# Macaron block on one core: turning the second block's x by DMA, moving statistics, loading a table first

## Chip, cores, metric

One core of a Trainium2 chip. The metric is the device time in microseconds of one execution; three executions of the kernel before took 483.12 to 486.16 us, with their median at 485.2 us.

## What is computed

Input x is (8, 256, 512) float32; the weights w_gate and w_up are (1376, 512), w_down is (512, 1376), each with only the values -s, 0 and s.

```python
def ffn(x):                      # on the rows of 512
    xf = x / 128.0
    inter = silu(xf @ w_gate.T) * (xf @ w_up.T)
    q = trunc(clip(inter * 128, -128, 127)).astype(int8)
    return trunc(clip((q @ w_down.T) * 128, -128, 127)).astype(int8)

x = x + 0.5 * ffn(layernorm(x))
x = x + attn(layernorm(x))       # attn(y) = y + softmax(q q^T / 16) q, over 256 channels, per position
x = x + 0.5 * ffn(layernorm(x))
```

In the attention, q is x with the 8 batches as the sequence, for each of 512 positions.

## The kernel before, in words

x is held in SBUF as 16 tiles of 128 rows (x_res). Both feed-forward parts go over 4 blocks of 4 tiles (512 rows): blocks 0 to 3 in the first part (f = 0), 4 to 7 in the second (f = 1). The attention lies between, from about 227 to 275 us. A block's work for TensorE is 11 units (1376 = 10 x 128 + 96 columns of gate and up), and then 44 down products (4 row tiles x 11, L516).

A unit (gate_up, L466) is 16 products of 128x512: gate and up, each with the high part of x (t_xhi, float32) and with the low part (t_xlo, float16, against half-precision copies of the weights made by GpSimd, L1400). Unit i uses PSUM banks i % 2 of gate and up, so a bank is wanted back two units later (L491). Behind a unit, engines hand on: ScalarE's silu (L720), VectorE's product gate x up (L1025), ScalarE's sign (L727), VectorE's doubling (L1016), two ScalarE copies to int8 and to bf16 (L733, L742). The down products of row tile 0 wait for each unit's last copy (L515).

Each next block's x has to be normalised on VectorE (statistics L926, aggregates L933, GpSimd's reciprocal root L1382 and L1385, apply L948 into xn), turned so that the 512 columns lie on partitions, and split into high (ScalarE) and low (VectorE) parts. There are two ways to turn it. In f = 0, TensorE transposes the 16 128x128 pieces of xn into PSUM (turn_x, L428) between a block's last unit and its down products; ScalarE copies the high part (L703), VectorE the rest (L971). In f = 1 (flips, L267), SP issues 16 DMAs of 64 KB (move_x, L351) that carry quarters of xn into stage slots (x_quarters), and VectorE transposes 32x32 pieces of these back into xn (flip, L979) in units 7 to 10; ScalarE's and VectorE's copies (L711, L986) follow from SBUF.

Block 0 also prepares the weights: SP loads rows of gate, up and down into the stage slots, x tiles first and the second block's 1 MB of x after the sixth weight pair (L322); TensorE turns them (L404, two or three slots a unit, two units ahead), ScalarE keeps their signs (L694), VectorE takes the scales (L1008, L1011), GpSimd casts halves. The last two down slots are turned and kept in units 9 and 10. Block 0's down products wait until all 33 slots are kept (L510). In f = 0's later blocks the weights are loaded again (load_again, L329) into stage slots 6 to 16 and checked against the signs (L811, L1054).

The order of work on each engine is the order of the code; every engine takes its instructions in that order and waits on semaphores. The SP queue carries all DMAs. ScalarE's automatic table loads come ahead of the first function that needs one.

Of the kernel before, what the change touches and what calls it, by code (L numbers as in the profile page):

```python
# [119 lines left out]
def macaron(nc, x, w_gate, w_up, w_down, out):  # L120
# [29 lines left out]
    with ExitStack() as ctx:  # L150
# [13 lines left out]
        x_quarters = stage[:, SLOTS - ST:SLOTS, :].rearrange("p s (a f) -> p s a f", a=4)  # L164
# [102 lines left out]
        def flips(m, f):  # L267

            return m.ternary and f == 1
# [32 lines left out]
        def sync_program(m, sp):  # L302
# [13 lines left out]
            for i in range(IT):  # L316
# [5 lines left out]
                if i == IT // 2:  # L322
                    load_x(1)
# [22 lines left out]
            def move_x(blk):  # L346

                sp.wait_ge(s.ln_done, ST * (blk + 1))
                for a in range(4):
                    for c in range(4):  # L350
                        sp.dma_start(x_quarters[32 * c:32 * c + 32, :, a, :],  # L351
                                     xn[32 * a:32 * a + 32, :, P * c:P * c + P]).then_inc(s.x_moved, 16)

            if m.ternary:
                for kind in range(3):
                    for i in range(IT):
                        load_again(kind, i)
# [7 lines left out]
            with sp.Fori(0, NB - 1) as j:  # L365
                if m.ternary:
                    move_x(NB + j + 1)
# [13 lines left out]
        def tensor_program(m, pe):  # L381
# [125 lines left out]
            def down(f, blk, first):  # L507
# [14 lines left out]
                if flips(m, f):  # L522
                    for st in range(2):
                        pe.wait_ge(s.down_copied, ST * (blk - 1) + st + 1)
# [3 lines left out]
                    for st in range(2, ST):  # L528
                        pe.wait_ge(s.down_copied, ST * (blk - 1) + st + 1)
# [37 lines left out]
            def ffn_block(f, j, first, last):  # L567
# [8 lines left out]
                else:  # L576
                    if not flips(m, f):
# [103 lines left out]
        def scalar_program(m, act):  # L681
# [18 lines left out]
            def keep_x(blk, st, n=None):  # L700

                act.wait_ge(s.turned_x, ST * blk + (st if n is None else n) + 1)
# [3 lines left out]
            def keep_flipped_x(f, j, k):  # L706

                if k == 0:
                    act.wait_ge(s.up_ready, (NB * f + j + 1) * IT)
                    act.wait_ge(s.x_flipped, ST * (j + 1))  # L710
# [118 lines left out]
            def ffn_block(f, j, first, last):  # L829
                blk = NB * f + j  # L830
                for i in range(IT):
# [11 lines left out]
                    if flips(m, f) and i == IT - 1:  # L843
# [10 lines left out]
                if not flips(m, f):  # L854
# [39 lines left out]
            if m.ternary:  # L894
                keep_weights(0)
# [24 lines left out]
        def vector_program(m, dve):  # L920
# [19 lines left out]
            def ln_apply(blk, st, tile, n=None, part=None):  # L940
# [3 lines left out]
                if m.ternary and not isinstance(blk, int) or m.ternary and blk >= NB:  # L944
# [30 lines left out]
            def flip(f, j, st):  # L975

                if st == 0:
                    dve.wait_ge(s.x_moved, 256 * (j + 1))
                nc.vector.transpose(xn[:, :, P * st:P * st + P].rearrange("p k (a t) -> p a k t", a=4),  # L979
                                    x_quarters[:, st, :, :].rearrange("p a (r k) -> p a k r", k=KC)  # L980
# [8 lines left out]

            def two_tiles_ahead(f, j, i):  # L990

                blk = NB * f + j + 1
                for st in range(2):
                    if i in (1, 2):
# [63 lines left out]
            def ffn_block(f, j, first, last):  # L1058
                blk = NB * f + j
                stats_at, apply_at = (3, 8) if first else (0, 6)  # L1060
                for i in range(IT - 1 if last else IT):
# [4 lines left out]
                    if flips(m, f) and not last:  # L1066
                        if i in (1, 2):
                            ln_stats_made(f, blk + 1, 2 * i - 1)
                        elif i >= IT - ST:
# [472 lines left out]
```

## Time and profile before

| | us |
|---|---|
| median of three runs | 485.2 |
| profiled execution, its own time | 483.8 |
| its span in the trace | 481.7 |
| TensorE busy | 465.0 |
| ScalarE busy | 346.1 |
| VectorE busy | 321.4 |
| GpSimd busy | 69.7 |

The profile is of one execution. Start times count from the start of its span; a line of a timeline gives start, duration, engine, line of the kernel, operation, output<-input, shapes, count, and in brackets how long the engine stood idle before and what ended that. Durations of instructions that follow each other overlap somewhat, so distances between starts are used where a chain is added up.

### The profile page before, as it was taken

What the parts mean: (1) busy time and instruction counts of PE and PEld (TensorE: products, weight loads), DVE (VectorE), ACT (ScalarE), POOL (GpSimd) and SP (SyncE); (2) the same over time, 40 slices, a digit from 0 to 9 for tenths busy, and PEclk for the clock granted to TensorE, in tenths of its full rate; (3) what the DMA queues carried; (4) which work ended last, traced back from release to release, by engine and by line L of the source; (5) the groups of instructions that cost most, each with busy time, mean ns of one, the idle gap of its engine ahead of it and who ended that gap; (6) DMA issues with size and microseconds to landing.
All of it is one profiled execution on the core that took longest, in us unless ns stands there. A gap on an engine that the chain in (4) does not pass through costs nothing.

```text
span 481.7 us, 7687 instructions
## 1 busy us (share of the span) xinstructions
PE 465.0 (97%) x2386; PEld 295.1 (61%) x2394; DVE 321.4 (67%) x678; ACT 346.1 (72%) x652; POOL 69.7 (14%) x136
## 2 busy tenths in 40 slices
PE   7999999999999999999899899999999999999994
PEld 4666655665665655654899666646655666555652
DVE  6456657778687857668798975477657664763334
ACT  3798777788688878796466546586668766876674
POOL 4332710500041001121121101000200020000000
PEclk9999999999999999999999999999999999999999
DMA  8992340322032300000000001202120202020002
GB/s 290 357 325 83 84 152 24 83 70 62 3 85 65 82 0 1 1 1 1 1 0 2 1 1 38 50 0 88 27 63 0 87 18 70 0 87 1 1 1 93
DMA packets 29381, 28.89 MB, mean 60 GB/s; under 512 B 3232, under 2 KB 19872, under 8 KB 29344
## 3 DMA queue, kind: packets, MB, share of 16 engines
q1 hardware_dynamic: 29344, 28.45, 19.4%
q8 instruction: 17, 0.28, 0.2%
q14 instruction: 20, 0.16, 0.1%
HBM read 21.10 MB, written 4.19 MB: 53 GB/s over the span
## 4 chain that ended last, share of the span: by engine, by line
PE 81%; DVE 6%; ACT 6%; issue 3%; SPq 2%; POOL 1%; DMA 0%; ACTq 0%; DVEq 0%; POOLq 0%
PE bank L499 58%; PE bank L516 11%; PE bank L590 3%; PE bank L638 2%; SPq L351 2%; PE bank L428 2%; PE bank L404 1%; DVE doubled L1016 1%; PE bank L584 1%; PE bank L615 1%; PE bank L628 1%; ACT inter L752 1%; ACT ints L733 1%; ACT signs L727 1%; ACT signs L754 1%
## 5 line engine op out<-in xcount | busy, mean ns | idle before, releaser
L1016 DVE SCALAR_TENSOR_TENSOR doubled<-signs,inter 128x512 int16<-128x512 int8 (+1 forms) x116 | 80.7, 696 | 62.6 <-ACT signs L727 41.0
L1025 DVE SCALAR_TENSOR_TENSOR inter<-bank,up_scale,inter 128x512 f32<-128x512 f32 (+1 forms) x86 | 64.1, 746 | 65.3 <-PE bank L499 57.7
L499 PE MATMUL bank<-t_xhi,t_wgate 128*128 128x512 f32 (+1 forms) x348 | 103.4, 418 | 0.9 <-ACT t_xhi L703 0.9
L720 ACT ACTIVATE inter<-bank,silu_scale 128x512 f32<-128x512 f32 (+1 forms) x88 | 60.5, 687 | 58.7 <-PE bank L499 55.7
L499 PE MATMUL bank<-t_xhi,t_wup 128*128 128x512 f32 (+1 forms) x348 | 98.1, 403 | 0.0
L499 PE MATMUL bank<-t_xlo,t_hgate 128*128 128x512 f16 (+1 forms) x348 | 89.7, 380 | 0.1
L499 PE MATMUL bank<-t_xlo,t_hup 128*128 128x512 f16 (+1 forms) x348 | 89.4, 379 | 0.0
L733 ACT ACTIVATE ints<-doubled 128x512 int8<-128x512 int16 (+1 forms) x116 | 72.7, 627 | 10.5 <-DVE doubled L1016 10.4
L499 PEld LDWEIGHTS bank<-t_xhi,t_wgate 128*128 128x128 f32 (+1 forms) x348 | 63.9, 186 | 18.3 <-ACT t_xhi L703 1.1
L499 PEld LDWEIGHTS bank<-t_xhi,t_wup 128*128 128x128 f32 (+1 forms) x348 | 64.5, 186 | 16.7
L727 ACT ACTIVATE signs<-inter 128x512 int8<-128x512 f32 (+1 forms) x86 | 53.3, 620 | 19.9 <-DVE inter L1025 19.6
L499 PEld LDWEIGHTS bank<-t_xlo,t_hup 128*128 128x128 f16 (+1 forms) x348 | 34.2, 100 | 40.5 <-issue 1.4
L516 PE MATMUL bank<-t_wdown,stage 128*128 128x512 bf16 (+1 forms) x258 | 56.9, 379 | 1.0 <-ACT stage L742 0.6
L499 PEld LDWEIGHTS bank<-t_xlo,t_hgate 128*128 128x128 f16 (+1 forms) x348 | 31.3, 100 | 41.8 <-issue 11.2
L742 ACT ACTIVATE stage<-ints 128x512 bf16<-128x512 int8 (+1 forms) x86 | 54.2, 630 | 2.7
L516 PEld LDWEIGHTS bank<-t_wdown,stage 128*128 128x128 bf16 (+1 forms) x264 | 25.4, 98 | 31.7 <-ACT stage L742 1.4
L1382 POOL TENSOR_TENSOR ln_ve<-ln_mv,eps 128x1 f32<-128x1 f32 (+1 forms) x21 | 7.9, 377 | 167.9 <-DVE ln_mv L933 160.2
L752 ACT ACTIVATE inter<-bank,down_scale 128x512 f32<-128x512 f32 x30 | 20.3, 676 | 5.8 <-PE bank L516 5.8
L1054 DVE SCALAR_TENSOR_TENSOR t_sign<-t_sign,scale_col,stage 128x512 int8<-128x512 int8 x33 | 24.2, 734 | 0.0
L1046 DVE SCALAR_TENSOR_TENSOR x_res<-ints,x_res 128x512 int8 (+1 forms) x30 | 20.7, 689 | 4.2 <-ACT ints L733 4.0
L926 DVE BATCH_NORM_STATS2 ln_st<-x_res 128x6 f32 (+1 forms) x28 | 18.6, 681 | 3.7 <-DMA x_res<-in_L_attn_x_dram 3.6
L811 ACT ACTIVATE t_sign<-stage 128x512 int8<-128x512 bf16 x33 | 20.3, 614 | 0.0
(105 smaller groups left out, 483.1 us busy)
## 6 DMA issues: line engine op xcount, KB each, us to landing
stage<-in_L_ffn_w_gate_dram SPq DMA_DIRECT2D x20, 256.0 KB, 6.0
stage<-in_L_ffn_w_up_dram SPq DMA_DIRECT2D x20, 256.0 KB, 4.1
stage<-in_L_ffn_w_down_dram SPq DMA_DIRECT2D x20, 256.0 KB, 4.5
out_dram<-x_res SPq DMA_DIRECT2D x15, 256.0 KB, 2.0
x_res<-in_L_attn_x_dram SPq DMA_DIRECT2D x3, 1024.0 KB, 9.3
stage<-xn SPq DMA_DIRECT2D x48, 64.0 KB, 2.0
x_res<-in_L_attn_x_dram SPq DMA_DIRECT2D x4, 256.0 KB, 3.4
stage<-in_L_ffn_w_gate_dram SPq DMA_DIRECT2D x2, 192.0 KB, 6.1
```

The source lines that it names most:

```text
L499: last = nc.tensor.matmul(to[0:isz[i], 0, :], w[:, k, P * i:P * i + isz[i]], m.xt[part][:, k, :], start=(opens and k == 0), stop=(closes a ...
L516: product = nc.tensor.matmul(bank[DOWN_BANK + st][:, 0, :], m.q[0:isz[i], i, P * st:P * st + P], m.wd[0:isz[i], i, :], start=(i == 0), sto ...
L720: nc.scalar.activation(inter[0:n, i % 2, :], bank[GATE_BANK + i % 2][0:n, 0, :], ACT.Silu, scale=silu_scale[0:n, i:i + 1] if m.ternary els ...
L727: nc.scalar.activation(signs[0:isz[i], i % 2, :], inter[0:isz[i], i % 2, :], ACT.Sign).then_inc(s.sign_done, 1)
L733: nc.scalar.activation(ints[0:n, p, :], doubled[0:n, p, :], ACT.Copy, scale=0.499).then_inc(s.int_ready, 1)
L742: nc.scalar.activation(m.q[0:isz[i], i, :], ints[0:isz[i], i % 2, :], ACT.Copy).then_inc(s.q_ready, 1)
L752: nc.scalar.activation(inter[:, p, :], y, ACT.Identity, scale=down_scale[:, 0:1] if m.ternary else 2 * ACT_SCALE)
L811: nc.scalar.activation(m.sign[:, i % 2, :], stage_upper[:, CHECK0 + i, :], ACT.Sign).then_inc(s.sign_ready, 1)
L1016: nc.vector.scalar_tensor_tensor(doubled[0:n, p, :], signs[0:n, p, :], -0.5, inter[0:n, p, :], ALU.mult, ALU.add).then_inc(s.doubled, 1)
L1025: nc.vector.scalar_tensor_tensor(inter[0:n, i % 2, :], bank[UP_BANK + i % 2][0:n, 0, :], up_scale[0:n, i:i + 1] if m.ternary else 2.0, int ...
L1046: nc.vector.scalar_tensor_tensor(x_res[:, tile, :], ints[:, p:p + 1, :], 0.5, x_res[:, tile, :], ALU.mult, ALU.add).then_inc(s.block_done, 1)
L1054: nc.vector.scalar_tensor_tensor(sign, sign, scale_col[:, bass.ds(slot, 1)], stage[:, CHECK0 + i, :], ALU.mult, ALU.not_equal, accum_out=v ...
```

## The change

The second block's x (block 1) is turned in the way of f = 1: flips holds for the first block too, block 0 has no turn_x behind it, and counters of turned and moved blocks are shifted. Its quarters go into stage slots 13 to 16 (the up weights of units 2 to 5), so SP's move waits for those, for their scales, and for the normalised tiles; reloads into these slots and GpSimd's clearing wait for the transposes. Block 1's x is loaded after the third weight pair, its statistics begin at unit 2, the apply comes in units 4 and 5, the four transposes in units 8 and 9, before and behind the doubling. GpSimd's roots go between the casts of units 5, 6 and 7. In f = 1, all four statistics stand in front of the block's first product, the apply comes in units 1 and 2, and the transposes in units 7 to 9. ScalarE loads the silu's table before anything else.

```diff
@@ -164 +164,2 @@
-        x_quarters = stage[:, SLOTS - ST:SLOTS, :].rearrange("p s (a f) -> p s a f", a=4)
+        x_quarters = [stage[:, slot:slot + ST, :].rearrange("p s (a f) -> p s a f", a=4)
+                      for slot in (CHECK0 + IT - ST, SLOTS - ST)]
@@ -267 +268 @@
-        def flips(m, f):
+        def flips(m, f, first):
@@ -269 +270,9 @@
-            return m.ternary and f == 1
+            return m.ternary and (f == 1 or first)
+        def turned_blocks(m, blk):
+            return blk - 1 if m.ternary and not (isinstance(blk, int) and blk == 0) else blk
+        def moved_blocks(f, j):
+            return j + 1 + f
@@ -322 +331 @@
-                if i == IT // 2:
+                if i == 2:
@@ -346 +355 @@
-            def move_x(blk):
+            def move_x(f, blk):
@@ -351 +360 @@
-                        sp.dma_start(x_quarters[32 * c:32 * c + 32, :, a, :],
+                        sp.dma_start(x_quarters[f][32 * c:32 * c + 32, :, a, :],
@@ -354,0 +364,3 @@
+                sp.wait_ge(s.turned_weight, place[CHECK0 + IT - 1] + 1)
+                sp.wait_ge(s.scales_ready, 2 * (CHECK0 + IT - up_slot))
+                move_x(0, 1)
@@ -356,0 +369,2 @@
+                        if kind == 0 and i == IT - ST:
+                            sp.wait_ge(s.x_flipped, ST)
@@ -367 +381 @@
-                    move_x(NB + j + 1)
+                    move_x(1, NB + j + 1)
@@ -522 +536 @@
-                if flips(m, f):
+                if flips(m, f, first):
@@ -524 +538 @@
-                        pe.wait_ge(s.down_copied, ST * (blk - 1) + st + 1)
+                        at_least(pe, s.down_copied, ST * (blk - 1) + st + 1)
@@ -529 +543 @@
-                        pe.wait_ge(s.down_copied, ST * (blk - 1) + st + 1)
+                        at_least(pe, s.down_copied, ST * (blk - 1) + st + 1)
@@ -577 +591 @@
-                    if not flips(m, f):
+                    if not flips(m, f, first):
@@ -702 +716 @@
-                act.wait_ge(s.turned_x, ST * blk + (st if n is None else n) + 1)
+                act.wait_ge(s.turned_x, ST * turned_blocks(m, blk) + (st if n is None else n) + 1)
@@ -710 +724 @@
-                    act.wait_ge(s.x_flipped, ST * (j + 1))
+                    act.wait_ge(s.x_flipped, ST * moved_blocks(f, j))
@@ -843 +857 @@
-                    if flips(m, f) and i == IT - 1:
+                    if flips(m, f, first) and i == IT - 1:
@@ -854 +868 @@
-                if not flips(m, f):
+                if not flips(m, f, first):
@@ -894,0 +909,2 @@
+                act.wait_ge(constants, 1)
+                load_table(ACT.Silu)
@@ -944 +960 @@
-                if m.ternary and not isinstance(blk, int) or m.ternary and blk >= NB:
+                if m.ternary:
@@ -978 +994 @@
-                    dve.wait_ge(s.x_moved, 256 * (j + 1))
+                    dve.wait_ge(s.x_moved, 256 * moved_blocks(f, j))
@@ -980 +996 @@
-                                    x_quarters[:, st, :, :].rearrange("p a (r k) -> p a k r", k=KC)
+                                    x_quarters[f][:, st, :, :].rearrange("p a (r k) -> p a k r", k=KC)
@@ -989,0 +1006,6 @@
+            def stats_of_next(f, j):
+                for st in range(ST):
+                    ln_stats(NB * f + j + 1, st, bass.ds(ST * (j + 1) + st, 1))
+                ln_stats_made(f, NB * f + j + 1, ST - 1)
@@ -994 +1016 @@
-                    if i in (1, 2):
+                    if i in (1, 2) and f == 0:
@@ -1060 +1082 @@
-                stats_at, apply_at = (3, 8) if first else (0, 6)
+                stats_at, apply_at = (2, 7) if first else (0, 6)
@@ -1066,6 +1088,8 @@
-                    if flips(m, f) and not last:
-                        if i in (1, 2):
-                            ln_stats_made(f, blk + 1, 2 * i - 1)
-                        elif i >= IT - ST:
-                            flip(f, j, i - IT + ST)
-                    if not flips(m, f) and not last and stats_at < i <= stats_at + ST:
+                    if flips(m, f, first) and not last:
+                        if first and i - stats_at in (1, 2):
+                            ln_stats_made(f, blk + 1, 2 * (i - stats_at) - 1)
+                        elif not first and i == 0:
+                            stats_of_next(f, j)
+                        elif i in (IT - 3, IT - 2):
+                            flip(f, j, 2 * (i - IT + 3) + (0 if first else 1))
+                    if not flips(m, f, first) and not last and stats_at < i <= stats_at + ST:
@@ -1076 +1100 @@
-                    if not flips(m, f) and not last and stats_at < i <= stats_at + ST:
+                    if not flips(m, f, first) and not last and stats_at < i <= stats_at + ST:
@@ -1082 +1106 @@
-                    if not flips(m, f) and not last:
+                    if not flips(m, f, first) and not last:
@@ -1101,3 +1125,13 @@
-                    if flips(m, f) and not last and i < 4:
-                        two_tiles_ahead(f, j, i)
-                    if not flips(m, f) and not last and i == IT - 2:
+                    if flips(m, f, first) and first and 0 <= i - stats_at < 4:
+                        two_tiles_ahead(f, j, i - stats_at)
+                    if flips(m, f, first) and first and i in (IT - 3, IT - 2):
+                        flip(f, j, 2 * (i - IT + 3) + 1)
+                    if flips(m, f, first) and not first and not last:
+                        if i == 0:
+                            for st in range(ST):
+                                ln_aggregate(st)
+                        elif i < 3:
+                            two_tiles_ahead(f, j, i + 1)
+                        elif i in (IT - 4, IT - 3):
+                            flip(f, j, 2 * (i - IT + 4))
+                    if not flips(m, f, first) and not last and i == IT - 2:
@@ -1116 +1150 @@
-                        if flips(m, f):
+                        if flips(m, f, first):
@@ -1378 +1412 @@
-            def rstd(aggregated, eps_added, ready, ve, mv, rs, j):
+            def rstd(aggregated, eps_added, ready, ve, mv, rs, j, parts=range(len(PARTS))):
@@ -1380 +1414,2 @@
-                for n, (lo, hi) in enumerate(PARTS):
+                for n in parts:
+                    lo, hi = PARTS[n]
@@ -1388,2 +1423,2 @@
-            def rstd_ln(blk):
-                rstd(s.ln_aggr, s.ln_eps, s.ln_rstd, ln_ve, ln_mv, ln_rs, blk)
+            def rstd_ln(blk, parts=range(len(PARTS))):
+                rstd(s.ln_aggr, s.ln_eps, s.ln_rstd, ln_ve, ln_mv, ln_rs, blk, parts)
@@ -1419,2 +1454,7 @@
-                halve_weights(range(2, 9))
-            rstd_ln(1)
+                halve_weights(range(2, 6))
+                rstd_ln(1, [0])
+                halve_weights([6])
+                rstd_ln(1, [1, 2])
+                halve_weights(range(7, IT))
+            else:
+                rstd_ln(1)
@@ -1422 +1461,0 @@
-                halve_weights(range(9, IT))
@@ -1423,0 +1463 @@
+                pool.wait_ge(s.x_flipped, ST)
```

## Rows read from the trace of the kernel before

**Rows 1.** The page's first part, busy time of each engine (share of the span).
```profile
PE 465.0 (97%) x2386; PEld 295.1 (61%) x2394; DVE 321.4 (67%) x678; ACT 346.1 (72%) x652; POOL 69.7 (14%) x136
```
**Rows 2.** Chain that ended last, in order of time: start us, us, what.
```profile
59.91 1.91 PE bank L428 x16
...
61.87 9.46 PE bank L516 x43
...
71.33 39.50 PE bank L499 x176
...
327.50 39.50 PE bank L499 x176
```
**Rows 3.** TensorE's timeline, end of block 4: start us, us, what [idle before <-releaser].
```profile
317.26 4.27 PE L516 MATMUL bank<-t_wdown,stage 128*128 128x512 bf16 x19
...
322.14 5.36 PE L516 MATMUL bank<-t_wdown,stage 96*128 96x512 bf16 x24 [0.60 <-ACT stage L742]
```
**Rows 4.** Timeline of TensorE's weight loads, unit 9 of block 0.
```profile
53.22 0.55 PEld L499 LDWEIGHTS bank<-t_xlo,t_hgate 128*128 128x128 f16 x4 [0.53 <-POOL t_hgate L1400]
```
**Rows 5.** VectorE's timeline, block 0.
```profile
38.85 0.75 DVE L1025 SCALAR_TENSOR_TENSOR inter<-bank,up_scale,inter 128x512 f32<-128x512 f32 x1 [1.56 <-PE bank L499]
...
51.97 0.75 DVE L1025 SCALAR_TENSOR_TENSOR inter<-bank,up_scale,inter 128x512 f32<-128x512 f32 x1 [1.47 <-PE bank L499]
...
54.38 0.20 DVE L1008 TENSOR_REDUCE scale_col<-stage 96x1 f32<-96x64 f32 x1
...
54.93 0.15 DVE L1011 TENSOR_SCALAR up_scale<-scale_col 96x1 f32<-96x1 f32 x1
...
58.29 0.99 DVE L948 TENSOR_SCALAR xn<-x_res,ln_mv,ln_rs 128x512 f32<-128x512 f32 x2
```
**Rows 6.** SP's timeline: the 16 DMAs in block 4 and in block 5.
```profile
295.31 11.41 SPq L351 DMA_DIRECT2D stage<-xn  x16
...
345.11 10.28 SPq L351 DMA_DIRECT2D stage<-xn  x16
```
**Rows 7.** VectorE's timeline, block 5, units 7 and 8.
```profile
356.86 1.10 DVE L979 STREAM_TRANSPOSE xn<-stage 128x512 f32<-128x512 f32 x1 [1.85 <-DMA stage<-xn]
...
357.88 0.71 DVE L1025 SCALAR_TENSOR_TENSOR inter<-bank,up_scale,inter 128x512 f32<-128x512 f32 x1
...
359.35 0.69 DVE L1016 SCALAR_TENSOR_TENSOR doubled<-signs,inter 128x512 int16<-128x512 int8 x1 [0.77 <-ACT signs L727]
...
359.96 1.10 DVE L979 STREAM_TRANSPOSE xn<-stage 128x512 f32<-128x512 f32 x1
```
**Rows 8.** ScalarE's timeline, block 0 and block 5.
```profile
16.21 1.28 ACT L720 ACT_TABLE_LOAD   x1
...
57.43 0.57 ACT L694 ACTIVATE t_wdown<-bank 96x512 bf16<-96x512 bf16 x1
...
358.62 0.63 ACT L727 ACTIVATE signs<-inter 128x512 int8<-128x512 f32 x1 [1.41 <-DVE inter L1025]
...
368.00 0.61 ACT L727 ACTIVATE signs<-inter 96x512 int8<-96x512 f32 x1
...
370.10 0.63 ACT L742 ACTIVATE stage<-ints 96x512 bf16<-96x512 int8 x1
```
**Rows 9.** TensorE's timeline, block 0's second unit and the start of the attention.
```profile
16.61 0.89 PE L404 MATMUL bank<-ident_bf,stage 128*128 128x128 bf16 x12
...
235.37 0.66 PE L628 MATMUL bank<-ident,stage 128*128 128x128 f32 x4 [1.99 <-DVE stage L1272]
```
**Rows 10.** Windows, start to 16.6 us: us, busy (x) by engine, PEclk, DMA share, GB/s.
```profile
0.00:16.60 16.60, 13.40 (x73) 7.95 (x74) 9.09 (x26) 7.38 (x13) 6.32 (x20) 1.00 0.91 306
```
**Rows 11.** Windows of half a us, after TensorE's last product: the same columns.
```profile
474.50:475.00 0.50, 0.12 (x2) 0.00 (x0) 0.50 (x1) 0.50 (x3) 0.00 (x0) 1.00 0.29 111
...
479.00:479.50 0.50, 0.00 (x0) 0.00 (x0) 0.00 (x0) 0.00 (x0) 0.00 (x0) 0.80 0.82 254
```
**Rows 12.** Groups by line, VectorE, 281 to 465 us: xcount | busy us, mean ns.
```profile
L926 DVE BATCH_NORM_STATS2 ln_st<-x_res 128x6 f32 (+1 forms) x12 | 7.6, 677 | 0.0
```

## Prediction

> **What bounds the kernel now.** I read the page's busy shares first, then the chain that ended last, then each engine's timeline around the places the change touches. TensorE is busy for 465.0 of 481.7 us [rows 1], so only what TensorE drops, or what it waits for, can move the end; VectorE (67%), ScalarE (72%) and GpSimd (14%) matter where TensorE waits for them. In the chain, block 0 ends with 1.91 us of 16 transposes on L428 (the turn of the second block's x), then 9.46 us of down products (43 shown of 44, 0.215 us each), and block 1's first product starts at 71.33 [rows 2]. In the second half, a block's eleven units take 39.50 us, 3.59 us each [rows 2]. TensorE pauses between products there in one place: in block 4 the down products start at 317.26, pause 0.60 us for the last tile of the intermediate (ScalarE L742) and end at 327.50, 10.24 us instead of 9.46 [rows 2, 3]. These are the two stretches that the change can shorten: 1.9 us and 0.8 us.
>
> **Block 0: what goes.** The 16 transposes, 1.91 us [rows 2]. The reordered POOL stream also lets the half-precision weights of unit 9 be cast before the statistics' square roots; the weight load that waited 0.53 us for them [rows 4] starts earlier. By TensorE's cadence about 0.25 us of that is real delay, so unit 10 would end near 59.7 instead of 59.91.
>
> **Block 0: what comes, and when.** The new path is: normalise four tiles, 16 DMAs on SP, four VectorE transposes, four ScalarE copies, four VectorE remainders. Its start: the last two normalisations stand behind the doubling of unit 5. That unit's product starts at 38.85 [rows 5]; product to doubling is 1.47 us, doubling to the next instruction 0.61 us [rows 7]; two normalisations take 0.99 us [rows 5]. The eleven one-column copies fit beside ScalarE's sign. That is 41.9; with 0.4 us for handovers and for GpSimd's cast running beside it I take 42.3.
>
> SP then issues the 16 DMAs one by one: 10.28 us for a set in block 5, 11.41 us in block 4, where one issue was slow [rows 6]. In block 5 the first issue starts at 345.11 and the first transpose, which waited for the data, at 356.86: 11.75 us [rows 6, 7]. So the first transpose of block 0 can start at F = 42.3 + 11.75 = 54.1, or 55.2 with a slow issue (1.13 us more). VectorE wants it at unit 8, and is free from 50.5 (51.97 less 1.47 us idle) [rows 5]. It stands 3.6 us in front of unit 8's product, with everything of VectorE queued behind it: that product, the doubling, unit 9's scales.
>
> Who waits for that is TensorE, at the down product, which needs the last down weights kept by ScalarE, and that copy stands in ScalarE's queue behind the sign of unit 9. From F: transpose 1.02, product to doubling 1.47, doubling 0.61, transpose 1.02 [rows 7], scales of unit 10 about 0.65 (54.38 to the end of 54.93's) [rows 5], transpose 1.02, product to sign 0.74 [rows 7, 8], the sign itself some 0.55 (0.61, overlapping the next), the weights' copy 0.57 and its signal 0.06 [rows 8]: F + 7.7 = 61.8. TensorE has been free since 59.7, so it stands 2.1 us. Then 20 products (4.3 us) bring it to the last intermediate tile at 66.1. ScalarE has, after that weights' copy, a silu, two copies of unit 9 and the first x copy ahead of the sign of unit 10 (about 3.3 us from the sign of unit 9, at 0.5 to 0.66 us each), and from sign to the end of the tile's copy 2.73 us (368.00 to 370.10 + 0.63) [rows 8]: F + 12.6 = 66.7. A second pause, 0.6 us; 24 products take 5.36 us more [rows 3], and block 1 starts at F + 18.0 = 72.1 instead of 71.33: 0.8 us later, 1.9 us later with a slow issue. Were x there at 50.5, TensorE would go through: 59.7 + 9.5 = 69.2, 2.1 us earlier. Between these ends, -2.1 and +1.9, I take +0.8, because the nearest row is the same 16 DMAs in block 5; the turning point, where the edit is worth nothing, is F = 53.3.
>
> **The second half.** With four statistics at a block's start the normalisation of the next block ends about one unit earlier (3 to 3.6 us), so the 16 DMAs land before VectorE wants them. VectorE waited 1.85 us for them in block 5 [rows 7], and longer in block 4, whose issue took 1.13 us more [rows 6]; TensorE stopped only in block 4, so 0.8 us comes back there and nothing in blocks 5 and 6, where the lateness was caught up by ScalarE and VectorE unseen. The price: four statistics of 0.677 us [rows 12] go ahead of the first product. Even if VectorE were free only when that product comes due (327.50 + 3.59 = 331.1), it would end 2.7 + 0.7 us later, at 334.5; TensorE wants that bank back for its third unit's second sweep, 327.50 + 7.18 + 0.9 = 335.6. It is hidden with 1.1 us to spare; if that cover were gone it would cost that difference once per block. At the blocks' end two transposes now stand together in front of unit 9's product, so ScalarE's last tile comes about 0.4 us later than its 370.73 [rows 8], while TensorE wants it at 327.50 + 39.50 + 20 x 0.215 = 371.3 [rows 2]: just hidden, 0 to 0.2 us a block.
>
> **The other edits.** The silu's table is loaded at 16.21 for 1.28 us on ScalarE now [rows 8]; TensorE runs on through it (turning weights at 16.61) [rows 9], so moving it is worth nothing; at the start ScalarE waits for its first weights anyway. The second block's 1 MB is loaded three steps earlier, so weights from the fourth pair on land 1 MB later. TensorE turns that step's from 16.61 [rows 9]; by 16.6 us 306 GB/s have brought 5.08 MB [rows 10], and x, four pairs, two down tiles and the second x are 4.72 MB: hidden by 0.36 MB, 1.2 us. GpSimd's clearing of the check slot and SP's reloads wait for the transposes now; the rows they load are read in block 1, at least 10 us later: nothing.
>
> **The sum.** Against the profiled execution's own 483.8 us (481.7 of span and 2.1 around it): +0.8 - 0.8 = 0.0, with a slow issue +1.1; I take +0.4. The three runs shown have their median at 485.2, the profiled one lies 1.4 below; the mean of all four is 484.6, and 484.6 + 0.4 = 485.0. This kernel's measurement tells about 1%, 4.9 us, from no change.
>
> **The rivals.** (a) *x lands in time.* Then block 0 gives 2.1 us and block 4 0.8: 481.7. For it: 1 MB at 306 GB/s [rows 10] is 3.4 us, so if the transfer and not the issue set the pace, x would be there at 45.7, before 50.5. Against it: all three sets of the second half took over 10 us to issue (two of them are [rows 6]). The Trainium skill, DMA: Bandwidth & Descriptors, "Issuing engines are not separate DMA queues", takes a queue's time to initiate DMAs as usually small relative to the DMA itself, which would make (a) the rule; the trace disagrees, with 10.28 us of issue for 1 MB. Chance 0.13.
>
> (b) *The pause lowers the clock.* TensorE would stand 2.1 to 3.2 us before block 0's down products. After a pause of 1.99 us the next products ran [rows 9] at a granted clock of 1.00, that is 2.4 GHz; at the kernel's end TensorE stops between 474.5 and 475.0 and the granted clock falls, through 0.80, between 479.0 and 479.5 [rows 11], 4.7 us after. If the shorter pause already took it to 1.2 GHz, the 9.5 us of down products could double; half of that, 4.8 us, on top of +0.4: 489.8. It decides where the pause is longer than 2.0 us, and so where F is later than about 54. The Trainium skill, TensorE: Matmul & The Clock Gate, "HAM oscillation", speaks for it: a DMA wait between bursts is what it names as the cause of re-throttling. Chance 0.06.
>
> (c) *The earlier load of x starves the first units.* From the point where the fourth step's weights land after 16.6 us, each us costs one, up to the 3.4 us of the 1 MB; half gives 484.6 + 0.4 + 1.7 = 486.7. The margin of 1.2 us speaks against it, uneven landing over 16 engines for it. Chance 0.07.
>
> (d) *The statistics in front stall blocks 5 and 6.* If VectorE ended its adds 1.5 us after the first product is due, the bank would come back 0.4 us late twice, and the last tile 0.2 us late three times: 486.4. Chance 0.04.
>
> **Chances and range.** Forecast (-0.8 to +2 us) 0.70, (a) 0.13, (b) 0.06, (c) 0.07, (d) 0.04. The range 482.3 to 487.2 takes in (c), (d) and the runs' own spread of 3 us, and leaves out (b) and most of (a). Faster by over 1%: 0.02, out of a larger (a) with luck in the runs; slower by over 1%: 0.04, out of (b); within 1%: 0.94.
>
> **What would show it.** After, VectorE idle some 3.6 us for stage<-xn before its first L979 near 54; SP issuing its 16 from about 42; TensorE pausing about 2 us, released by ScalarE's copy of the last down weights, and again about 0.6 us for L742; block 1's products starting near 72.1; no transposes at block 0's end; no pause in block 4's down products, and its SP set starting some 3.5 us earlier in the block; one table load less before block 0's first silu. A first transpose before 53.3, or no pause of TensorE ahead of block 0's down products, would make the step wrong; so would a granted clock below 1.00 near 62.

## The result, and the profile after

The changed kernel takes 488.59 us (median of 5 runs, 488.12 to 491.39), the kernel before 485.2 (5 runs, 483.12 to 486.16): ratio 1.0098, 95% interval 1.0075 to 1.0121. It is slower by 3.4 us, and its profiled execution has a span of 486.5 us instead of 481.7. The busy line hardly differs from [rows 1]: TensorE is busy as long as before, although 16 transposes are gone.

```profile
PE 465.6 (96%) x2378; PEld 293.1 (60%) x2378; DVE 326.4 (67%) x682; ACT 344.5 (71%) x652; POOL 68.7 (14%) x136
```

The chain of waits (start us, us, what) shows where the time went. It answers to [rows 2]:

```profile
53.80 2.68 DMA stage<-xn
...
56.50 0.04 DVE xn L995
...
63.49 0.58 ACT t_wdown L708
...
64.12 12.49 PE bank L530 x44
...
322.48 9.63 PE bank L530 x44
...
332.11 39.50 PE bank L513 x176
...
430.33 39.51 PE bank L513 x176
```

Block 1 starts at 64.12 + 12.49 = 76.61 instead of 71.33, 5.28 us later; block 7 starts 4.79 us later (430.33 against 425.54). So block 0 loses 5.3 us and the second half gives 0.5 back. Of block 0's loss, 2.25 us is the later start of the down products (64.12 against 61.87) and 3.03 us is their length (12.49 against 9.46). In block 4 the 44 products are one piece of 9.63 us, where they took 10.24 with a pause of 0.60 in [rows 2, 3]. TensorE's timeline has the pause ahead of block 0's down products:

```profile
64.12 12.49 PE L530 MATMUL bank<-t_wdown,stage 128*128 128x512 bf16 x44 [3.80 <-ACT t_wdown L708]
```

Windows of half a us over that pause (busy by engine, granted clock, DMA share, GB/s) show what goes with the long products. TensorE's last product ends at 60.3; the clock goes to half, 1.2 GHz, at 63, ahead of the first down product, and comes back at 69.8:

```profile
60.00:60.50 0.50, 0.32 (x2) 0.00 (x0) 0.50 (x1) 0.48 (x1) 0.00 (x0) 1.00 0.00 0
...
62.50:63.00 0.50, 0.00 (x0) 0.00 (x0) 0.42 (x1) 0.05 (x1) 0.00 (x0) 1.00 1.02 180
63.00:63.50 0.50, 0.00 (x0) 0.00 (x0) 0.00 (x0) 0.50 (x2) 0.00 (x0) 0.51 0.95 361
...
69.50:70.00 0.50, 0.50 (x3) 0.19 (x2) 0.47 (x1) 0.50 (x1) 0.00 (x0) 0.66 1.02 365
70.00:70.50 0.50, 0.50 (x4) 0.25 (x3) 0.50 (x2) 0.02 (x1) 0.00 (x0) 1.00 0.91 303
```

The pause begins further up. VectorE's timeline has the two pairs of applies (L964) and the first transpose (L995), which answer to [rows 5, 7]; SP's has the moves; GpSimd's has the first root (L1417), which the first pair waited for:

```profile
37.70 1.57 DVE L964 TENSOR_SCALAR xn<-x_res,ln_mv,ln_rs 128x512 f32<-128x512 f32 x2 [0.75 <-POOL ln_rs L1420]
...
39.84 0.75 DVE L1047 SCALAR_TENSOR_TENSOR inter<-bank,up_scale,inter 128x512 f32<-128x512 f32 x1
...
42.31 1.58 DVE L964 TENSOR_SCALAR xn<-x_res,ln_mv,ln_rs 128x512 f32<-128x512 f32 x2
...
56.50 1.10 DVE L995 STREAM_TRANSPOSE xn<-stage 128x512 f32<-128x512 f32 x1 [5.47 <-DMA stage<-xn]
```
```profile
43.98 10.42 SPq L360 DMA_DIRECT2D stage<-xn  x16
```
```profile
28.42 0.61 POOL L1435 CAST t_hup<-t_wup 128x512 f16<-128x512 f32 x1
36.16 0.69 POOL L1417 TENSOR_TENSOR ln_ve<-ln_mv,eps 128x2 f32<-128x2 f32 x1 [7.12 <-issue]
```

The view of the root's line has two more records, of GpSimd's sequencer (count, ns, first and last start):

```profile
L1417 POOLq MODIFY_POOL_CONFIG  x2: 7/7/7, 29.1 to 29.1; - x2
```

So unit 5's product comes a microsecond later than in [rows 5], the applies take 1.57 us a pair instead of 0.99, the moves leave at 43.98, and the first transpose starts at 56.50 instead of the forecast 54.1. And GpSimd's root begins at 36.16, though its statistics were ready at 32.55: it comes 7.1 us behind a pair of records that name a change of GpSimd's configuration. In the kernel before the same pair stood behind the casts of unit 8, where no apply of that part of the block waited for it:

```profile
L1382 POOLq MODIFY_POOL_CONFIG  x2: 5/5/5, 42.5 to 42.5; - x2
```
```profile
50.02 0.19 POOL L1382 TENSOR_TENSOR ln_ve<-ln_mv,eps 128x2 f32<-128x2 f32 x1 [7.57 <-issue]
```

### The profile page after: what moved, and what is told of

It reads as the page before. It is cut to its first block, busy times and chain, and to the rows that moved or that the text cites. A ratio compares the mean times of both kernels' runs of the same rounds, so it can differ in the third digit from the quotient of the medians.

```text
span 486.5 us, 7671 instructions
## 1 busy us (share of the span) xinstructions
PE 465.6 (96%) x2378; PEld 293.1 (60%) x2378; DVE 326.4 (67%) x682; ACT 344.5 (71%) x652; POOL 68.7 (14%) x136
## 4 chain that ended last, share of the span: by engine, by line
PE 83%; DVE 5%; ACT 4%; SPq 2%; issue 2%; DMA 2%; ACTq 0%; DVEq 0%
PE bank L513 61%; PE bank L530 12%; PE bank L604 3%; PE bank L652 2%; SPq L360 2%; PE bank L418 1%; PE bank L442 1%; PE bank L629 1%; DMA stage<-in_L_ffn_w_up_dram 1%; PE bank L642 1%; DVE doubled L1038 1%; ACT inter L766 1%; ACT signs L768 1%; ACT t_xhi L717 1%; DMA stage<-xn 1%
## 5 line engine op out<-in xcount | busy, mean ns | idle before, releaser
L530 PE MATMUL bank<-t_wdown,stage 128*128 128x512 bf16 (+1 forms) x264 | 61.2, 392 | 3.8 <-ACT t_wdown L708 3.8
L1417 POOL TENSOR_TENSOR ln_ve<-ln_mv,eps 128x1 f32<-128x1 f32 (+1 forms) x21 | 7.8, 369 | 164.9 <-DVE ln_mv L949 157.7
L995 DVE STREAM_TRANSPOSE xn<-stage 128x512 f32<-128x512 f32 x16 | 16.9, 1084 | 5.5 <-DMA stage<-xn 5.5
```

The lines of the kernel that those rows point to most:

```text
L530: product = nc.tensor.matmul(bank[DOWN_BANK + st][:, 0, :], m.q[0:isz[i], i, P * st:P * st + P], m.wd[0:isz[i], i, :], start=(i == 0), sto ...
```

## The experiments

Two questions: does the clock's fall behind the pause explain the long down products (theory: it adds some 3 us; rivals: they are slow for another reason, or the earlier load or the second half cost the time), and why was x 2.4 us late? Ratios are to the kernel before, run beside each.

**Filling the pause.** 16 products that nobody reads run in the pause:

```
+ pe.wait_ge(s.weight_ready, place[down_slot + IT - 3] + 1)
+ keep_clock(16, 5)
  pe.wait_ge(s.weight_ready, SLOTS)
```


> The changed kernel, with 16 idle products of TensorE (0.215 us each, 3.4 us) issued into the pause ahead of block 0's down products; all waits stay. Theory (the late x makes a pause of 3.8 us, and the pause lowers TensorE's clock, which costs another 3.0 us in the down products): the pause for the last down weights stays as it is on ScalarE's side, the granted clock stays 1.00 from 62 to 70, the 44 down products take about 9.5 to 10.1 us instead of 12.49 (a second pause of up to 0.7 us for the last tile of the intermediate may show now), and the time is 2.4 to 3.0 us under the changed kernel's 488.6: 485.6 to 486.2, ratio to the kernel before 1.001 to 1.003. Rival (the down products are slow for another reason, the DMAs that land beside them from 62 to 70): they still take about 12.5 us and the time stays at 488.6, ratio 1.007 to 1.010.

TensorE's timeline of this run:

```profile
60.74 3.62 PE L601 MATMUL bank<-ident_bf 128*128 128x512 bf16 x16
64.97 4.26 PE L533 MATMUL bank<-t_wdown,stage 128*128 128x512 bf16 x19 [0.61 <-ACT t_wdown L711]
...
69.66 5.36 PE L533 MATMUL bank<-t_wdown,stage 96*128 96x512 bf16 x24 [0.42 <-ACT stage L759]
```

The clock stayed at 1.00; the down products ran from 64.97 to 75.02, 10.05 us with a pause of 0.42, instead of 12.49. With the clock held, the products are 2.4 us shorter, though the same reloads ran beside them; so the clock made them long, and not the DMAs. The idle products put their start 0.85 us later, so block 1 began at 75.02, 1.6 us earlier than in the changed kernel. The time did not follow: 488.43, ratio 1.0084 (1.0056 to 1.0111).

**The turn put later.** In block 0 the transposes go behind the products that TensorE waits for, and ScalarE's sign and copies of unit 10 ahead of its copies of x:

```
- elif i in (IT - 3, IT - 2):
-     flip(f, j, 2 * (i - IT + 3) + (0 if first else 1))
  ...
+ if flips(m, f, first) and first and i == IT - 2:
+     flip(f, j, 0)
+     flip(f, j, 1)
  ...
```


> The changed kernel with block 0's four transposes moved behind the products that TensorE waits for: two behind unit 9's doubling, one behind unit 10's product, one behind unit 10's doubling; ScalarE takes unit 10's sign and copies ahead of the four x copies. All work is still done, only the order differs. Theory (VectorE stands for x ahead of unit 8's product, and the products queued behind it are what hurts): no pause ahead of the down products, they start near 60.2 and take 9.5 us, block 1 starts near 69.7 instead of 76.6, clock 1.00; the time is about 7 us under the changed kernel, 481.6, ratio to the kernel before 0.992 to 0.994. Rival (turning by DMA and VectorE costs more than the transposes in whatever place, since x's copies on ScalarE and VectorE then stand ahead of block 1): block 1 starts no earlier than 71.3, ratio 0.998 or more.

TensorE didn't pause: down products from 60.38 for 9.45 us, block 1 from 69.83, 6.8 us earlier than in the changed kernel. Time 482.59, ratio 0.9971 (0.9953 to 0.9988): a smaller gain than expected (0.992 to 0.994).

**The second half and the table alone**, on the kernel before: stats_of_next, the transposes a unit earlier and the load of the silu's table, with block 0 and its POOL order left as before:

```
+ if i == 0:
+     stats_of_next(f, j)
+ elif i in (IT - 3, IT - 2):
+     flip(f, j, 2 * (i - IT + 3) + 1)
  ...
```


> The kernel before with two parts of the change alone: the statistics, apply and transposes of the second half in their new places, and the silu's table loaded first. Block 0 is turned by TensorE as before. Theory: the pause of 0.60 us in block 4's down products goes, blocks 5 and 6 gain up to 0.1 us of pause each, the table moves nothing: 0.5 us less than before, ratio 0.997 to 1.001. Rival (the statistics in front hold up the blocks' starts): block 5 and 6 are longer by over 0.4 us each, ratio above 1.002.

Ratio 0.9993 (0.9972 to 1.0014), as expected: the loss isn't here.

**Half of the moves.** Half of the second block's x isn't moved in block 0, so the transposes turn part of what was there earlier:

```
+ if f == 0 and c >= 2:
+     continue
  ...
```


> The changed kernel with 8 of the 16 DMAs that turn block 1's x left out (half of its pieces are not moved; VectorE transposes what lies there). Theory (16 issues of 0.64 us on SP set when x is there): the first transpose starts 5.1 us earlier, near 51.4 instead of 56.5, TensorE pauses less than 0.3 us ahead of the down products, clock 1.00, block 1 starts near 69.9, ratio 0.992 to 0.995. Rival (a fixed latency of the first use of this path, not the issues, sets it): the first transpose starts less than 2 us earlier and the ratio stays above 1.002.

The first transpose began at 50.82, the down products at 59.91 without a pause, and block 1 at 69.36; ratio 0.9973 (0.9954 to 0.9992). So the moves, not the transposes, set the lateness. Half the moves is also half the data, so this run alone doesn't tell the issue from the transfer; but in the changed kernel SP issued its 16 one behind the other, 0.60 us each, while the DMA engines were busy for 0.43 to 0.45 of the time (46 to 54 us). The time again came short by some 1.5 us.

**Why the times came short.** The four profiles so far all showed the clock at half for 1.9 to 3.4 us at the start of the attention, which those of before and after don't, and 74.65 us instead of 73.13 from the chain's last product of block 3's units to its first of block 4's. In windows of 1 us of the late-turn kernel, TensorE's 1.99 us pause (up to 233.88) is followed by:

```profile
233.00:234.00 1.00, 0.12 (x1) 0.13 (x2) 1.00 (x5) 0.39 (x1) 0.00 (x0) 1.00 0.00 0
234.00:235.00 1.00, 1.00 (x7) 1.00 (x8) 0.83 (x3) 0.22 (x1) 0.00 (x0) 0.59 0.00 0
235.00:236.00 1.00, 1.00 (x6) 1.00 (x5) 0.00 (x0) 1.00 (x5) 0.80 (x2) 0.50 0.00 0
```

Four kernels fill this pause with 8 products that nobody reads: the changed one, the one with the first pause filled, the late turn, and the kernel before.

```
  turn_values(0, 0)
+ keep_clock(8, 7)
  steps_of_attention(pe, attend)
```


> The changed kernel with 8 products whose result nobody reads (GpSimd and VectorE untouched) put ahead of the first transposes of the probabilities, where TensorE pauses 1.99 us at the start of the attention. The profiles of four other kernels show the clock at about half from 0.6 us behind this pause, for some 3 us, and 74.65 us from the end of block 3 to block 4; those of before and after show no fall and 73.13. Theory: the fall comes in some executions only and is what spreads the times of all these kernels over 1.5 to 2 us; filled, the clock stays at 1.00 there, block 3's end to block 4's start is 73.1 us in the profile, and the times lie at the lower end of the changed kernel's, 487.0 to 488.2, within 0.6 us of each other. Rival (the spread has another cause): times spread over 1.5 us or more as before, median near 488.6.

> The changed kernel with TensorE's pause ahead of the down products of block 0 filled by 16 idle products, as in an earlier run, and the pause at the start of the attention by 8. The earlier run showed the down products back at the full clock but the time unchanged, at 488.4. Theory: the attention's fall of the clock hid the gain there; with it gone, the time is 1.6 to 2.4 us under that of the kernel with the attention filled alone, 485.0 to 486.2. Rival (idle products in the pause bring nothing in time): the same as with the attention filled alone.

> The changed kernel with block 0's transposes behind the products that TensorE waits for (an earlier run: ratio 0.9971, span 481.4 with the attention's fall of the clock in its profile), and the attention's pause filled by 8 idle products. Theory: block 1 starts near 69.8, the attention takes 73.1 instead of 74.65, span near 479.9, time 480.8 to 482.0, ratio 0.993 to 0.995 to the kernel before. Rival (the fill changes nothing): 482.6, ratio 0.997.

> The kernel before with the attention's pause filled by 8 idle products and nothing else. Theory: its slower times (485.2 to 486.2) are executions in which the clock fell behind that pause; filled, all times lie near its faster ones, 483.0 to 484.0, ratio 0.996 to 0.998 to the kernel before. Rival (the fill changes nothing): times over 483 to 486, ratio 0.999 to 1.001.

All four profiles held the clock there. Over the whole study 6 of the 11 profiles without the fill show the fall, and none of the 5 with it. The times moved less clearly: changed kernel 488.06, ratio 1.0085 (1.0062 to 1.0107), spread 1.6 us, where 0.6 was expected; with both pauses filled 487.17, 1.0065 (1.0041 to 1.0090), 0.9 us lower where 1.6 to 2.4 was expected, with overlapping intervals (in its profile the clock had fallen already, behind a wait of 2.11 us for a bank in unit 10, so that the idle products came too late); late turn 481.52, 0.9953 (0.9936 to 0.9970), the time within what was expected and the ratio just above it; before 483.67, 0.9986 (0.9970 to 1.0002), between theory and rival. So the attention's clock may be a part of the spread and is not the whole. Another part may be what three profiles of this group show: ahead of its reduction over the partitions GpSimd stood 7.49, 7.69 and 8.26 us, and TensorE then waited 0.5, 1.1 and 1.4 us for the casts behind it; in the changed kernel's own profile it stood 6.88 us and TensorE didn't wait.

**Why x was late.** The first suspicion was that the transfers held GpSimd up; the second was its casts beside the applies.

```
- for j in range(2, NB):
-     load_x(j)
  ...
  move_x(0, 1)
+ for j in range(2, NB):
+     load_x(j)
```


> The changed kernel with the loads of x for blocks 2 and 3 issued after the 16 moves, so that the DMA queues are empty from about 29 us to the moves. In the changed kernel GpSimd's first root of block 1 began at 36.16 us although its statistics were ready at 32.55, with the releaser named issue. Theory A (GpSimd's next instructions came late because the transfers of x filled the queues): the root begins near 33 to 33.5, the first pair of applies no longer waits 0.75 us for it and unit 5's product starts near 39.1 instead of 39.84; the last part of x also lands faster, so that VectorE's first transpose starts near 55 to 55.6 instead of 56.50. Rival (the delay is GpSimd's own): the root stays at 36.1 to 36.2, unit 5's product at 39.8, the first transpose at 55.9 to 56.5.

```
- rstd_ln(1, [0])
- halve_weights([6])
- rstd_ln(1, [1, 2])
- halve_weights(range(7, IT))
+ rstd_ln(1)
+ pool.wait_ge(s.ln_done, 2 * ST)
+ halve_weights(range(6, IT))
```


> The changed kernel with GpSimd's casts of unit 6 and later put behind the four applies of block 1. Theory B (the applies took 1.57 us a pair because GpSimd casts beside them): both pairs take 1.0 us or less, unit 5's product starts near 39.3 instead of 39.84, the applies are done near 42.7 instead of 43.9, the first transpose starts near 55.3 instead of 56.50, TensorE's pause ahead of the down products is 2.6 to 2.9 us instead of 3.80. Rival (the pair is as slow by itself): pairs stay at 1.57, the first transpose near 56.5, the pause near 3.8.

> Both edits together: x of blocks 2 and 3 loaded behind the moves, casts of unit 6 and later behind the applies. If both causes are right, the first transpose starts near 54.1 to 54.6 us, as the prediction had it, the down products start at 61.8 to 62.3 after a pause of 2.0 to 2.6 us. Then either the clock holds and block 1 starts 18.0 us behind the first transpose, at 72.1 to 72.6 (ratio to the kernel before 1.001 to 1.003, what the prediction's sum said), or the clock falls in this pause as well, the down products take 12 to 12.5 us and block 1 starts at 74 to 74.8 (ratio 1.005 to 1.008). If the causes are wrong, the first transpose stays at 55.5 or later and block 1 at 75.5 or later.

With x of blocks 2 and 3 loaded later the root did not move: 36.80 behind 7.62 us of idling, the first transpose at 56.93, and the one run took 487.46. The first suspicion fell. With the casts later both pairs of applies took 1.00 us, by VectorE's timeline:

```profile
37.73 1.00 DVE L964 TENSOR_SCALAR xn<-x_res,ln_mv,ln_rs 128x512 f32<-128x512 f32 x2 [0.48 <-POOL ln_rs L1420]
...
41.44 1.00 DVE L964 TENSOR_SCALAR xn<-x_res,ln_mv,ln_rs 128x512 f32<-128x512 f32 x2
```

So the second held. The root still came at 36.25, and the first pair still waited 0.48 us for it, but the moves left at 42.53 instead of 43.98, and the first transpose came at 54.62. But the edit holds up something else: block 0's own unit 6 needs its casts, and TensorE waited for them in the middle of the unit; the clock fell there too, and the pause that was to shorten was gone only because TensorE came to it late (its down products began at 63.76). TensorE's timeline and a window behind the wait:

```profile
43.16 1.89 PE L513 MATMUL bank<-t_xlo,t_hgate 128*128 128x512 f16 x4 [2.26 <-POOL t_hgate L1435]
```
```profile
43.00:43.50 0.50, 0.34 (x1) 0.13 (x2) 0.06 (x1) 0.00 (x0) 0.50 (x2) 0.50 0.00 0
```

A single run gave 485.50. Both edits together brought such a wait again, 2.55 us with a fall of the clock, a first transpose at 55.31, between what was forecast for right and for wrong causes, and 487.46, ratio 1.0065 (1.0045 to 1.0086). With that wait in it, the run doesn't settle what it was to settle.

**GpSimd's configuration.** The record at 29.1 us was left. If the change of configuration sets the root, the root moves with it:

```
- halve_weights(range(2, 6))
+ halve_weights(range(2, 5))
  rstd_ln(1, [0])
- halve_weights([6])
+ halve_weights([5, 6])
  rstd_ln(1, [1, 2])
- halve_weights(range(7, IT))
+ halve_weights([7])
+ pool.wait_ge(s.ln_done, 2 * ST)
+ halve_weights(range(8, IT))
```


> The changed kernel with GpSimd's order in block 0 changed: the first roots of block 1 behind the casts of unit 4 instead of unit 5, then the casts of units 5 and 6, the other roots, the casts of unit 7, and those of units 8 to 10 behind the last apply. Two earlier runs refuted the transfers as the reason why the first root came at 36.16 us though its statistics were ready at 32.55, and confirmed that a pair of applies takes 1.00 us instead of 1.57 where GpSimd doesn't cast beside it. Theory: ahead of the first root GpSimd changes its configuration (a record of 29.1 us on the root's line, 7.05 us ahead of the root; in the kernel before 42.5 and 50.02), and this, not the data, sets the root. Put behind unit 4's casts, that begins near 26.0 and the root at 33.0 to 33.6; no wait of the applies, unit 5's product near 39.0 to 39.3, the moves issued from 42.4 to 42.8, the first transpose at 54.6 to 55.4 instead of 56.50, the down products start 7.6 us later at 62.2 to 63.0, after a pause of 1.9 to 2.7 us. If the clock holds through it, block 1 starts at 72.6 to 73.5 (as the prediction's sum, with its first transpose 0.5 to 1.3 later), ratio to the kernel before 1.002 to 1.005; if it falls, 74.5 to 76, ratio 1.006 to 1.009. Rival (the root's delay is something else): the root stays at 36 and the first transpose at 56 or later.

GpSimd, VectorE, SP, TensorE and the chain of this run:

```profile
L1417 POOLq MODIFY_POOL_CONFIG  x2: 7/7/7, 26.4 to 26.4; - x2
```
```profile
33.58 0.18 POOL L1417 TENSOR_TENSOR ln_ve<-ln_mv,eps 128x2 f32<-128x2 f32 x1 [7.21 <-DVE ln_mv L949]
```
```profile
37.47 0.97 DVE L964 TENSOR_SCALAR xn<-x_res,ln_mv,ln_rs 128x512 f32<-128x512 f32 x2
...
54.33 1.09 DVE L995 STREAM_TRANSPOSE xn<-stage 128x512 f32<-128x512 f32 x1 [3.42 <-DMA stage<-xn]
```
```profile
42.49 10.41 SPq L360 DMA_DIRECT2D stage<-xn  x16
```
```profile
62.20 4.26 PE L530 MATMUL bank<-t_wdown,stage 128*128 128x512 bf16 x19 [2.07 <-ACT t_wdown L708]
66.89 5.36 PE L530 MATMUL bank<-t_wdown,stage 96*128 96x512 bf16 x24 [0.43 <-ACT stage L756]
```
```profile
72.25 39.50 PE bank L513 x176
```

The root came 7.2 us behind the records again, now at 33.58. (The profile names the statistics as what released it, but these were ready at 32.88, and the next root began 0.02 us behind its own.) No apply waited or was slowed, the moves left at 42.49, x was there at 54.33, TensorE paused 2.07 and 0.43 us at the full clock, and block 1 started at 72.25. Time 484.44, ratio 1.0005 (0.9988 to 1.0022): the change with GpSimd's stream put in this order is level with the kernel before. Nothing else was edited, so the 3.4 us hang on that order.

The edit moves the root and the casts at once. The run with the casts later tells the two apart as far as the moves go: there the root came as late as in the changed kernel and the moves left at 42.53, as early as here. So it was the casts beside VectorE that made the moves late. The change of configuration had its part, by the timelines, in that it held the casts of unit 6 back to 37.63, beside the applies; the wait for the root itself was 0.75 us.

**The earlier load of x.** Alone on the kernel before, and undone in the late turn with the attention filled:

```
- if i == IT // 2:
+ if i == 2:
      load_x(1)
```


> The kernel before with one edit of the change alone: x of block 1 loaded behind the weights of unit 2 instead of unit 5. In the profiles GpSimd's reduction over the partitions at 21 us is preceded by a first change of configuration, 6.04, 6.19 and 6.14 us long in the three kernels that load x at unit 5, and 6.2 to 8.3 in the ten that load it at unit 2; above some 7.3 TensorE waited 0.5 to 1.4 us for the casts behind it. Theory: the earlier load lengthens it, since the transfers are denser there: 6.4 us or more in this profile, and the time 0 to 0.8 us over that of the kernel before, ratio 1.000 to 1.002. Rival (chance of the executions, or another part of the change): 6.0 to 6.2, ratio 0.999 to 1.001.

> The version with block 0's transposes behind the products that TensorE waits for and the attention's pause filled (ratio 0.9953 in an earlier run, its profile with 1.1 us lost to GpSimd's first change of configuration), with the load of x of block 1 put back to unit 5. If the earlier load costs something: no wait of TensorE for casts near 24 us, block 1 from 69.2 to 69.6, span 479.4 to 480.0, time 480.5 to 481.5 with less spread, ratio 0.992 to 0.995. If it costs nothing: 481.5 as before, ratio 0.995.

The code shows the first; the second is its reverse. Alone, GpSimd's first change took 6.12 us, ratio 0.9991 (0.9976 to 1.0006): the rival was right, and by itself the load costs nothing that these runs can tell. Undone, the change took 6.05 us, block 1 started at 68.86 and the span was 478.7; time 481.43, ratio 0.9946 (0.9926 to 0.9965), against 0.9953 for the same kernel with the load early, again no difference that these runs can tell. Over all profiles, the four that load x at unit 5 show 6.04 to 6.19 us ahead of the reduction and the twelve that load it at unit 2 show 6.12 to 8.26; whether the load has a part in that beside the other edits stays open. This version is the fastest of all, 0.5% under the kernel before.

## Why the prediction was wrong

Two terms failed. Block 1 was forecast at 72.1 and started at 76.61, 4.5 us later: about 2.4 us of it because the first transpose came late, and about 2.2 because the down products took 12.49 us instead of 10.3 with their second pause, at half the clock for 5.7 us, which the sum had put at nothing.

- **Start of the new path** ("that is 41.9; with 0.4 us for handovers and for GpSimd's cast running beside it I take 42.3"): the moves left at 43.98. The 0.4 us is the term that was too small. The casts beside VectorE cost 1.48 us: each pair of applies took 1.57 or 1.58 us instead of 1.00, and the doubling between them 1.02 instead of 0.69. The sum had taken the doubling from block 5 and the applies from the end of block 0, where no cast runs beside them. With the casts out of the way the same step measured 42.53, and 42.49 with the stream reordered. The root's change of configuration, which moved with the root from behind unit 8 to behind unit 5 and which held the casts back, was not priced either, though its 7.57 us stood in the trace of before. So did the price of the casts, in block 0's own rows: a doubling at 1.07 us and an apply at 0.81, each beside a cast.

```profile
40.82 0.61 POOL L1400 CAST t_hgate<-t_wgate 128x512 f16<-128x512 f32 x1 [3.13 <-ACT t_wgate L694]
40.90 1.07 DVE L1016 SCALAR_TENSOR_TENSOR doubled<-signs,inter 128x512 int16<-128x512 int8 x1
...
52.55 0.61 POOL L1400 CAST t_hgate<-t_wgate 128x512 f16<-128x512 f32 x1
52.63 0.81 DVE L948 TENSOR_SCALAR xn<-x_res,ln_mv,ln_rs 128x512 f32<-128x512 f32 x1
```

- **Issue and landing** (11.75 us): 12.52 in the changed kernel, where the last move landed in 2.68 us instead of 2.06; 11.84 with the stream reordered, landing 2.02. Why it was 0.6 longer, and 0.9 to 1.2 longer in three other runs with the changed order, is open.
- **From the first transpose to the down products** (7.7 us): 7.62, and 7.87 reordered. Right, term by term.
- **First pause** (2.1 us): 3.80, as the first transpose came 2.4 us late and TensorE's last product ended at 60.3 instead of 59.7, its unit 10 having waited for a bank behind that transpose; 2.07 where it came when forecast. **Second pause** (0.6): covered by the slow products; 0.43 reordered. **Block 1's start** (72.1): 76.61; 72.25 reordered. With the stream reordered the sum came out from the moves on; that the clock held there through a pause of 2.07 us is partly luck, by the falls counted behind the 1.99 us pause.
- **The clock**, left out of the sum and given 0.06 as rival (b), is the second term that failed. Its condition (a first transpose later than about 54) was right in direction; its price of 4.8 us measured 3.03 in the stage. The Trainium skill, TensorE: Matmul & The Clock Gate, "HAM oscillation", which was weighed for it, names a DMA wait between bursts as what lowers the clock. The trace agrees: TensorE stood, at the end of a chain of waits, for x that came by DMA, and 0.50 was granted in the last part of the pause and behind it. The chance was too small because one row, 1.99 us without a fall, was taken for what such a pause does; the same pause was followed by a fall in 6 of the 11 profiles in which it stands unfilled.
- **Second half** (-0.8, then 0 to 0.2 a block): block 4's pause is gone, 10.24 to 9.63, and blocks 5 and 6 take 0.1 more each. Right in kind, 0.4 us in all where the sum had 0.8. **Table**: one load, at 0.80 us, no effect on TensorE. Right. **Earlier load**: hidden as forecast.
- Rival (a), x in time, is what half the moves showed: block 1 at 69.36 (forecast for that case 69.2).

## What to carry to other kernels

Take the duration of a step from rows where the other engines do what they will do beside it: the rows that went into this sum had no casts beside them, the new place had. When work is moved within an engine's stream, look for idle time that the profile puts down to issue in front of the moved instruction, and for a record of the sequencer on its line: that cost moves along and holds back what stands behind it. A forecast pause of TensorE of some 2 us is to be priced with the clock's fall as a case of real weight (1.5 us in the attention here, 3.0 in block 0). If a turn through DMAs is late by the issue of its set, put what the other engines wait for ahead of it rather than hurrying the moves.

## What had not been expected of the hardware

- GpSimd stood idle for 6.0 to 9.1 us ahead of its reduction over the partitions, and again ahead of the first root after it, in all 16 profiles, behind records that name a change of configuration; the casts between them ran without one. The Trainium skill, GPSIMD Engine Reference, "Instruction dispatch", gives some 6 us for the first call to freshly loaded code. In the kernel before, the 6.04 us ahead of the reduction agree; the 7.57 ahead of the root are a quarter more. That the time differs by some 2 us from profile to profile, and that TensorE waits for what is behind it once it is long, is seen here; why it differs is open.
- An apply that takes 0.50 us alone takes 0.79 beside GpSimd's casts, and a doubling 1.02 instead of 0.69.
- The clock fell within or just behind pauses of 1.99 (in 6 of 11 profiles), 2.11, 2.26, 2.55, 3.80, 3.81 and 4.23 us, and did not at one of 2.07.
